# A tower of five layers on eight cores: the turn of the inverse's blocks moved ahead in VectorE's order, and its transfers shared between two queues

## Chip, cores, metric

One Trainium2 chip, eight NeuronCores, float32 data. Each core computes one of the eight batch entries, without exchange between cores. The metric is the device time in microseconds (us) of the slowest core. The engines are TensorE (PE; its weight loads are PEld), VectorE (DVE), ScalarE (ACT), GpSimd (POOL) and SyncE (SP), which issues most transfers.

## The reference, cut to what matters

For an input of 8 x 1 x 512 x 256 five layers follow each other, each with a residual: softmax attention, a gated delta layer with a squared ReLU behind it, a mixture of experts, a long convolution, and a low-rank feed-forward layer. The change touches the second:

```
def step(Sst, inp):                      # 512 steps, 8 heads of 128 x 128
    q_t, k_t, v_t, a_t, b_t = inp
    Sst = Sst * a_t[..., None, None]
    kv = jnp.einsum('bhd,bhde->bhe', k_t, Sst)
    delta = (v_t - kv) * b_t[..., None]
    Sst = Sst + jnp.einsum('bhd,bhe->bhde', k_t, delta)
    o_t = jnp.einsum('bhd,bhde->bhe', q_t, Sst) * scale
    return (Sst, o_t)
...
gate = (h @ Wg).reshape(b, s, H, DV)
o = rms_norm(o) * o_norm_w * jax.nn.silu(gate)
return o.reshape(b, s, H * DV) @ Wo
...
x = x + h
m = ln_scale * rms_norm(x)
y = jnp.square(jax.nn.relu(m @ W_fc)) @ W_proj
return x + y
```

## The kernel before

The delta stage (`delta_stage`) cuts the 512 steps into four tiles (t = 0 to 3) of 128. Within a tile the recurrence becomes products of matrices with the inverse of a 128 x 128 triangular matrix per head, eight heads at once. The stage has no planner: every engine runs one list of calls, in the order in which it is written, and semaphores tie the lists together. One tile goes through these steps:

- `key`, `query`, `project`: projections on TensorE, silu on ScalarE; `keys_turned`, `queries_turned` transpose them; `key_products` on TensorE and `decayed_products` (L1659) on VectorE make the matrix whose inverse is needed.
- The inverse starts with its 32 x 32 diagonal blocks. SyncE's `fetch_blocks(t)` writes them to memory and reads them back into `mblk`, one block per partition. `start_rows(t)` (L1677) sets `yrow`, and `solve_rows(t, first, end)` (L1686, L1687) does rows first to end, two VectorE instructions each, 31 rows in a tile. After the last row `rows_done` rises.
- SyncE's `place_rows(t)` waits for `rows_done`, stores the rows to memory with four transfers (L1283), waits until all have landed (`rows_out`), and fetches them with four transfers (L1291) to their places in `Y`, counted by `rows_in`. Each transfer has 32 KB. From tile 2 on the fetch also waits until the inverse of two tiles before has been used.
- `turn_blocks(t)` on VectorE (L1699) waits for `rows_in` and transposes three diagonal blocks into `T64`; `turned` rises. This is "the turn".
- Four levels (`level_a32`, `level_b32`, `level_a64`, `level_b64`) build the whole inverse from the blocks, each a group of small products on TensorE (L1948, L1959 and L1961, L1971, L1981) and a copy on ScalarE (L1405, L1412 and L1414, L1420, L1426).
- `deltas(t)` (TensorE L2012, ScalarE L1475 and L1481) uses the inverse; `state_steps`, `from_deltas` follow on TensorE, `next_state`, `outputs` on VectorE (L1725 to L1742). From tile 1 on `from_state(t)` and VectorE's `residues(t)` (L1714) come before `deltas(t)`. `scaled_values` (L1706) scales the values for them.
- `square_output` (ScalarE L1491), `output_sums` (VectorE L1749), a power on GpSimd and `gated` (L1758) finish the tile's output; `middle` (L1764 on), `hidden` (TensorE L2064) and `squared_hidden` (L1778), `down` and `row` are the layer behind it. Tile t's come one turn of the loop later, beside tile t+1.

ScalarE has, at the places that the change touches, `decay(2)` (two exponentials between two table loads), then `values(0)`, `level_a32(0)`; and after tile 0's `deltas(0)`: `project(V_, 1, Vs, (0,))`, `decay_rates(3)` (L1388, eight instructions), `project(V_, 1, Vs, (1,))`, `square_output(0)`, `decay(3)`, `level_a32(1)`. In TensorE's list the project calls, `decays(3)` and `level_a32(1)` stand in that order too. SyncE loads three weights of 1 MB each between `fetch_blocks(2)` and `place_rows(1)`.

Of the kernel before, what the change touches and what calls it, by code (L numbers as in the profile page):

```python
# [1052 lines left out]
def delta_stage(nc, w, ident, minus_half, resid, residual_norm, used, room, qkvg, wq_rooms, projections, experts,  # L1053
# [8 lines left out]
    G = GH // HG  # L1062
    N32 = 32
    KEPT = 3
    EXPERTS_AHEAD = 2
    WARM = 6
    K_, Q_, V_, G_ = range(4)
    last = NT - 1
    with ExitStack() as ctx:
# [164 lines left out]
        def diagonal(p):  # L1234
            return slice(N32 * p, N32 * (p + 1))
# [6 lines left out]
        def cut_rest(eng, n, turn):  # L1242
            for k, cols in enumerate(cuts(n)):
                eng.wait_ge(hi_done, turn + k)
                eng.tensor_tensor(wq_lo[n][:, :, cols], wq_whole(n)[:, :, cols], wq_hi[n][:, :, cols].bitcast(F32),
                                  ALU.subtract).then_inc(wq_cut[n], 1)

        @block.sync
        def _(sp):
            for to, name in ((wab, "wab"),):  # L1250
                sp.dma_start(to[:, :, :], w[name].rearrange("(c p) n -> p c n", p=P)).then_inc(weights_in, 16)
            sp.dma_start(dtb[:, :], w["dtb"].partition_broadcast(P)).then_inc(weights_in, 16)
            sp.dma_start(alog[:, :], w["alog"].partition_broadcast(P)).then_inc(weights_in, 16)
            sp.dma_start(upto[:, :], w["upto"]).then_inc(weights_in, 16)
            sp.dma_start(beyond[:, :], w["beyond"]).then_inc(weights_in, 16)
            sp.dma_start(ones[:, :], w["ones"]).then_inc(weights_in, 16)
            sp.dma_start(past[:, :], w["past"]).then_inc(weights_in, 16)
            stored_taps.store(sp, taps)
            projections.load(sp, w, G_)
            stored_taps.wait(sp)  # L1260
            for c in range(ND):
                fb[c].wait_full(sp, ("RT", c))
            projections.load(sp, w, V_)
            sp.dma_start(yinit[:, :, :], w["yinit"]).then_inc(masks_in, 16)
            sp.dma_start(onw[:, :], w["onw"].rearrange("o e -> e o")).then_inc(masks_in, 16)

            def fetch_blocks(t):
                sp.wait_ge(mp_done, t + 1)
                for b in range(4):
                    sp.dma_start(blocks[t, :, b, :, :].rearrange("h j i -> j h i"),  # L1270
                                 mps[t % KEPT][diagonal(b), :, 0, diagonal(b)]).then_inc(blocks_out, 16)
                sp.wait_ge(blocks_out, (t + 1) * 4 * 16)
                if t >= 2:
                    sp.wait_ge(rows_done, t - 1)
                for par in range(4):
                    sp.dma_start(mblk[diagonal(par), t % 2, :, :], blocks[t, :, :, :, :].rearrange("h b j i -> (h b) j i"))\
                      .then_inc(blocks_in[t % 2], 16)

            def place_rows(t):
                sp.wait_ge(rows_done, t + 1)  # L1280
                across = rows[t, :, :, :, :].rearrange("h b (s q) i -> (h b) s q i", q=4)
                for par in range(4):
                    sp.dma_start(across[:, :, par, :], yrow[diagonal(par), :, :]).then_inc(rows_out, 16)  # L1283
                sp.wait_ge(rows_out, (t + 1) * 4 * 16)
                if t == 0:
                    sp.wait_ge(zeros_done, 1)
                if t >= 2:
                    for k in range(G):
                        stb[k].wait_full(sp, ("W", t - 2, k))
                for b in range(4):  # L1290
                    sp.dma_start(Y[diagonal(b), t % 2, :, diagonal(b)],  # L1291
                                 rows[t, :, b, :, :].rearrange("h r i -> r h i")).then_inc(rows_in, 16)

            fetch_blocks(0)
            fetch_blocks(1)
            place_rows(0)
            fetch_blocks(2)
            for f in range(2):
                fb[f].wait_full(sp, ("proj", Q_, last, f))
            for k, (to, name) in enumerate(((wo, "Wo"), (wfc, "Wfc"), (wproj, "Wproj"))):  # L1300
                sp.dma_start(to[:, :, :], w[name].rearrange("(c p) n -> p c n", p=P)).then_inc(late_in[k], 16)
            place_rows(1)
            fetch_blocks(3)
            place_rows(2)
            place_rows(3)
            sp.wait_ge(r_done, last)
            for k in range(G):
                stb[k].wait_full(sp, ("W", last, k))
            for e in range(EXPERTS_AHEAD):
                experts.load(sp, w, e)  # L1310
# [30 lines left out]
        def _(act):  # L1341
# [49 lines left out]
            def decay(t):  # L1391
                if t > 0:
                    act.preload_act_table_set("exp_and_others")
                    act.wait_ge(mp_done, t)
                for k in range(G):
                    bank, h = of_tri(("decay", t, k))
                    h.wait_full(act, ("decay", t, k))
                    act.activation(heads(E, k), split(bank), ACT.Exp).then_inc(h.free, 1)
                act.preload_act_table_set("silu_and_others")
# [37 lines left out]
            def values(t):  # L1437
                values_free(t)
                project(V_, t, Vs)
# [103 lines left out]
            turn("kT", 2)  # L1543
            query(3)
            decay(2)
            values(0)
            level_a32(0)
            turn("qT", 3)
# [6 lines left out]

            deltas(0)
            values_free(1)
            project(V_, 1, Vs, (0,))
            decay_rates(3)
            project(V_, 1, Vs, (1,))  # L1560
            square_output(0)
            decay(3)
# [34 lines left out]
        def _(dve):  # L1597
# [237 lines left out]
            reduce_square(Q_, 3)  # L1835
            start_rows(1)
            decayed_products(2)
            solve_rows(1, 0, 3)
            turn_blocks(0)
            scaled_values(0)  # L1840
            solve_rows(1, 3, LAST_ROW)

            next_state(0)
            outputs(0)
            scale_keys(3)
            output_sums(0)
            start_rows(2)
            solve_rows(2, 0, 4)
            scaled_values(1)
            gated(0)  # L1850
            turn_blocks(1)
            solve_rows(2, 4, 22)
            decayed_products(3)

            for t in range(1, NT):
                residues(t)
                if t == 1:
                    solve_rows(2, 22, LAST_ROW)
                if t == 2:
                    solve_rows(3, 18, LAST_ROW)  # L1860
                middle(t - 1)
                if t < last:
                    next_state(t)
                outputs(t)
                output_sums(t)
                if t < last:
                    turn_blocks(t + 1)
                if t == 1:
                    start_rows(3)
                    solve_rows(3, 0, 4)  # L1870
                squared_hidden(t - 1)
                gated(t)
                if t < last:
                    scaled_values(t + 1)
                row(t - 1)
                if t == 1:
                    solve_rows(3, 4, 18)
# [1148 lines left out]
```

## Time and profile before

| | us |
|---|---|
| median of 3 runs | 549.29 (546.85 to 568.28) |
| profiled execution | 550.03 |
| span of its slowest core, 5 | 548.2 |
| spans of the others | 534.6 to 544.2 |
| PE, DVE, ACT, POOL busy on core 5 | 462.4, 311.0, 278.4, 213.6 |

The profiled execution is one run; its span goes from the first to the last instruction of a core, and 1.8 us of the time lie outside it. Rows below are of one core and give times from the start of that core's span; "x4" means that four instructions are merged into the row, with the time from the start of the first to the end of the last. In brackets stands how long the engine sat idle before, and who ended that. "SPq" and "ACTq" are transfers that the queues of SyncE and ScalarE issue; their duration is that of the issue, not of the transfer.

### The profile page before, as it was taken

What the parts mean: (1) busy time and instruction counts of PE and PEld (TensorE: products, weight loads), DVE (VectorE), ACT (ScalarE), POOL (GpSimd) and SP (SyncE); (2) the same over time, 40 slices, a digit from 0 to 9 for tenths busy, and PEclk for the clock granted to TensorE, in tenths of its full rate; (3) what the DMA queues carried; (4) which work ended last, traced back from release to release, by engine and by line L of the source; (5) the groups of instructions that cost most, each with busy time, mean ns of one, the idle gap of its engine ahead of it and who ended that gap; (6) DMA issues with size and microseconds to landing.
All of it is one profiled execution on the core that took longest, in us unless ns stands there. A gap on an engine that the chain in (4) does not pass through costs nothing. (4 is left out here: it accounts for less than half of the span.)

```text
span 548.2 us, 7916 instructions; the slowest of 8 cores (534.6 to 548.2 us)
## 1 busy us (share of the span) xinstructions
PE 462.4 (84%) x2890; PEld 348.3 (64%) x2890; DVE 311.0 (57%) x750; ACT 278.4 (51%) x491; POOL 213.6 (39%) x157
## 2 busy tenths in 40 slices
PE   6846738899699795949989799879999999998977
PEld 4412213337577574737968688767788888896742
DVE  0773615336466789787768733644945555456511
ACT  1488587651746993555444334227555455441042
POOL 6299999970206101010010100276985553103400
PEclk8855957859579997898999989999999999998978
DMA  5476230100070122710300102006386131000001
GB/s 131 164 181 110 53 156 2 43 0 1 18 206 5 45 49 53 246 20 2 64 6 1 20 1 106 0 9 222 93 261 238 31 77 34 1 2 1 1 1 38
DMA packets 38477, 36.89 MB, mean 67 GB/s; under 512 B 22691, under 2 KB 29454, under 8 KB 38438
## 3 DMA queue, kind: packets, MB, share of 16 engines
q1 hardware_dynamic: 38070, 35.79, 23.1%
q10 hardware_dynamic: 368, 0.59, 0.4%
q8 instruction: 23, 0.38, 0.3%
q14 instruction: 16, 0.13, 0.1%
HBM read 30.67 MB, written 5.28 MB: 66 GB/s over the span
## 5 line engine op out<-in xcount | busy, mean ns | idle before, releaser
L810 DVE TENSOR_REDUCE maxima<-scores 128x2 f32<-128x1024 f32 x32 | 38.1, 1220 | 36.8 <-PE scores L864 36.8
L1321 POOL TENSOR_TENSOR ro<-osum,minus_half 128x8 f32<-128x8 f32 x4 | 6.5, 1636 | 129.5 <-DVE osum L1750 129.5
L739 ACT ACTIVATE probs<-scoresT 128x512 f32<-128x512 f32 x64 | 34.7, 595 | 16.5 <-PE scoresT L889 13.1
L889 PE MATMUL scoresT<-qstack,kstack 64*128 64x512 f32 x64 | 26.6, 640 | 19.0 <-ACT probs L739 14.3
L2437 DVE SCALAR_TENSOR_TENSOR pre<-m_ups,b,up 128x512 f32<-128x512 f32 (+1 forms) x27 | 20.1, 745 | 39.5 <-ACT up L2345 39.1
L2345 ACT ACTIVATE up<-m_ups,b 128x512 f32<-128x512 f32 (+1 forms) x27 | 18.5, 685 | 44.4 <-PE m_ups L2517 44.4
L889 PEld LDWEIGHTS scoresT<-qstack,kstack 64*128 64x128 f32 x64 | 12.4, 253 | 33.4 <-ACT probs L739 26.4
L1350 ACT ACTIVATE qkvg<-g_front 128x512 f32<-128x512 f32 x32 | 18.6, 598 | 25.0 <-PE g_front L1899 24.9
L864 PE MATMUL scores<-kstack,qstack 64*128 64x512 f32 x64 | 20.5, 635 | 11.3 <-DVE maxima L810 5.5
L1686 DVE TENSOR_TENSOR ytmp<-yrow,mblk 128x60 f32<-128x60 f32 (+24 forms) x124 | 26.3, 212 | 5.0 <-DMA mblk<-g_blocks 0.3
L1687 DVE TENSOR_TENSOR yrow<-yrow,ytmp 128x60 f32<-128x60 f32 (+24 forms) x124 | 26.2, 211 | 4.3
L899 PE MATMUL heads<-probs,vones 128*32 128x256 f32 x256 | 28.1, 527 | 0.0
L1317 POOL TENSOR_TENSOR rk<-norm,minus_half 128x8 f32<-128x8 f32 x4 | 6.6, 1639 | 53.1 <-DVE norm L1639 53.1
L2424 DVE TENSOR_TENSOR m_hT_lo<-pre,m_hT_hi 128x512 fp32r<-128x512 f32 (+1 forms) x27 | 23.1, 856 | 7.3 <-ACT pre L2331 7.3
L2511 PE MATMUL m_ups<-m_XT_hi,vg_hi 128*128 128x512 f32 (+1 forms) x60 | 24.1, 402 | 1.5 <-DVE pre L2437 0.8
L864 PEld LDWEIGHTS scores<-kstack,qstack 64*128 64x128 f32 x64 | 7.8, 240 | 26.7 <-DVE maxima L810 15.1
L2511 PE MATMUL m_ups<-m_XT_hi,vg_lo 128*128 128x512 f32 (+1 forms) x60 | 23.6, 393 | 0.0
L2285 POOL TENSOR_TENSOR m_rest_lo<-w,m_rest_hi 128x512 fp32r<-128x512 f32 (+1 forms) x12 | 12.9, 1095 | 23.8 <-ACT m_rest_hi L2339 23.8
L1025 POOL TENSOR_TENSOR vg_lo<-qkvg,vg_hi 128x352 fp32r<-128x352 f32 x20 | 20.7, 1063 | 0.4
L2495 PE MATMUL m_outs<-m_rest_hi,m_hT_hi 128*128 128x256 f32 (+1 forms) x72 | 20.5, 284 | 0.0
L2495 PE MATMUL m_outs<-m_rest_hi,m_hT_lo 128*128 128x256 f32 (+1 forms) x72 | 20.3, 282 | 0.0
L2495 PE MATMUL m_outs<-m_rest_lo,m_hT_hi 128*128 128x256 f32 (+1 forms) x72 | 20.1, 280 | 0.0
(404 smaller groups left out, 1341.8 us busy)
## 6 DMA issues: line engine op xcount, KB each, us to landing
qkvg<-in_w SPq DMA_DIRECT2D x9, 704.0 KB, 6.5
w<-in_w2a SPq DMA_DIRECT2D x9, 256.0 KB
staged<-qk_hi SPq DMA_DIRECT2D x8, 256.0 KB, 5.5
mblk<-g_blocks SPq DMA_DIRECT2D x16, 128.0 KB, 2.7
inv<-in_inv SPq DMA_DIRECT2D x1, 2048.0 KB, 13.3
staged<-qk_lo SPq DMA_DIRECT2D x4, 256.0 KB, 5.5
room<-in_Wk SPq DMA_DIRECT2D x1, 1024.0 KB, 7.1
room<-in_Wq SPq DMA_DIRECT2D x1, 1024.0 KB, 9.1
```

The source lines that it names most:

```text
L739: act.activation(probs[:, n % RING, i, :], scoresT[:, i % 2, :], ACT.Exp, scale=0.25)\
L810: dve.tensor_reduce(maxima[:, t, 2 * p:2 * p + 2], scores[:, 2 * (u % 2):2 * (u % 2) + 2, :], AXX, ALU.max).then_inc(score_free, 1)
L864: mm = pe.matmul(scores[:, 2 * (u % 2) + j, :], qstack[rows, p, t * P:(t + 1) * P], kstack[rows, p, :], start=True, stop=True)
L889: pe.matmul(scoresT[:, i % 2, :], kstack[rows, p, t * P:(t + 1) * P], qstack[rows, p, :], start=True, stop=True).then_inc(scoreT_full, 1)
L899: mm = pe.matmul(heads[32 * i:32 * i + 32, g % 2, cols], vones[:, t, 4 * g + i, :], probs[:, n % RING, i, cols], start=(t == 0 and half == ...
L1025: ins = pool.tensor_tensor(self.lo[e % self.RING][:, i, c, :], self.whole[e % 2][:, i, c, :], self.hi[e % self.RING][:, i, c, :].bitcast(F ...
L1686: inv(dve, dve.tensor_tensor(ytmp[:, 0:r, 0:n], known, coupling, ALU.mult))
L1687: inv(dve, dve.tensor_tensor(yrow[:, 0:r, j + 1:], yrow[:, 0:r, j + 1:], ytmp[:, 0:r, 0:n], ALU.subtract))
L2424: dve.tensor_tensor(hT_lo[0:s, e % 2, m, :], pre[0:s, k, :], hT_hi[0:s, e % 2, m, :].bitcast(F32), ALU.subtract).then_inc(hid_done, 1)
L2437: dve.scalar_tensor_tensor(out=pre[0:s, k, :], in0=ups[0:s, k, 1, :], scalar=b13[0:s, e, 1, m:m + 1], in1=up[0:s, k, :], op0=ALU.add, op1= ...
L2495: mm = pe.matmul(outs[:, k, j // 2, (j % 2) * D:(j % 2 + 1) * D], a[0:rows, k, m, j * P:(j + 1) * P], b[0:rows, m, :], start=(m == 0 and i ...
L2511: pe.matmul(ups[0:s, k, i, :], a[e % weights.RING][:, i, c, cols], XT_hi[:, c, :], start=(c == 0 and a is weights.hi), stop=False)
```

## The change

`place_rows` is split into `store_rows` and `fetch_rows`, which take the engine and the list of blocks. For tiles 0 and 1 (`SHARED = 2`) SyncE stores and fetches blocks 0 and 1, ScalarE blocks 2 and 3. Each fetch waits until all four stores have landed. In VectorE's list `turn_blocks` moves ahead: for tile 0 before the first three rows of tile 1; for tile 1 before `scaled_values(1)`, `output_sums(0)`, four rows of tile 2 and `gated(0)`, with `start_rows(2)` before it; for tiles 2 and 3 before `output_sums`. Rows 16 to 21 of tile 2 move from before `decayed_products(3)` to behind `residues(1)`.

```diff
+        def store_rows(eng, t, parts):
+            eng.wait_ge(rows_done, t + 1)
+            across = rows[t, :, :, :, :].rearrange("h b (s q) i -> (h b) s q i", q=4)
+            for par in parts:
+                eng.dma_start(across[:, :, par, :], yrow[diagonal(par), :, :]).then_inc(rows_out, 16)
+
+        def fetch_rows(eng, t, parts):
+            eng.wait_ge(rows_out, (t + 1) * 4 * 16)
+            if t == 0:
+                eng.wait_ge(zeros_done, 1)
+            if t >= 2:
+                for k in range(G):
+                    stb[k].wait_full(eng, ("W", t - 2, k))
+            for b in parts:
+                eng.dma_start(Y[diagonal(b), t % 2, :, diagonal(b)],
+                              rows[t, :, b, :, :].rearrange("h r i -> r h i")).then_inc(rows_in, 16)
...
             def place_rows(t):
...
+                halves = (0, 1) if t < SHARED else range(4)
+                store_rows(sp, t, halves)
+                fetch_rows(sp, t, halves)
...
@@ ScalarE
             decay(2)
+            store_rows(act, 0, (2, 3))
+            fetch_rows(act, 0, (2, 3))
             values(0)
...
             deltas(0)
             values_free(1)
+            store_rows(act, 1, (2, 3))
             project(V_, 1, Vs, (0,))
             decay_rates(3)
+            fetch_rows(act, 1, (2, 3))
             project(V_, 1, Vs, (1,))
...
@@ VectorE
             decayed_products(2)
-            solve_rows(1, 0, 3)
             turn_blocks(0)
             scaled_values(0)
-            solve_rows(1, 3, LAST_ROW)
+            solve_rows(1, 0, LAST_ROW)

             next_state(0)
             outputs(0)
             scale_keys(3)
+            start_rows(2)
+            turn_blocks(1)
+            scaled_values(1)
             output_sums(0)
-            start_rows(2)
             solve_rows(2, 0, 4)
-            scaled_values(1)
             gated(0)
-            turn_blocks(1)
-            solve_rows(2, 4, 22)
+            solve_rows(2, 4, 16)
             decayed_products(3)
...
                 residues(t)
                 if t == 1:
-                    solve_rows(2, 22, LAST_ROW)
+                    solve_rows(2, 16, LAST_ROW)
...
                 outputs(t)
-                output_sums(t)
                 if t < last:
                     turn_blocks(t + 1)
+                output_sums(t)
```

## Rows read from the trace of the kernel before

**Rows 1.** VectorE in order of time, core 5, tile 0: start, duration, instruction
```profile
211.54 2.48 DVE L1659 TENSOR_TENSOR room<-g_tri,E 128x512 f32<-128x512 f32 x4
...
215.52 1.33 DVE L1699 STREAM_TRANSPOSE T<-Y 32x256 f32<-32x256 f32 x3
```

**Rows 2.** SyncE's queue in order of time, core 5: start, duration, transfers
```profile
206.16 2.50 SPq L1283 DMA_DIRECT2D g_rows<-yrow  x4
...
210.09 1.80 SPq L1291 DMA_DIRECT2D Y<-g_rows  x4
...
231.99 2.47 SPq L1283 DMA_DIRECT2D g_rows<-yrow  x4
...
235.87 3.24 SPq L1291 DMA_DIRECT2D Y<-g_rows  x4
...
268.16 2.47 SPq L1283 DMA_DIRECT2D g_rows<-yrow  x4
...
272.04 1.79 SPq L1291 DMA_DIRECT2D Y<-g_rows  x4
```

**Rows 3.** From issue to landing: stores, then the fetches of tile 0, of tile 1
```profile
g_rows<-yrow SPq DMA_DIRECT2D x8, 32.0 KB, 2.0
...
DMA to landing us min/median/max: 2.9/3.0/3.0
...
DMA to landing us min/median/max: 1.8/2.6/3.4
```

**Rows 4.** Both queues issuing at once, core 5, attention stage
```profile
17.35 2.54 ACTq L605 DMA_DIRECT2D kstack<-qk_hi  x4
...
17.98 1.12 SPq L605 DMA_DIRECT2D qstack<-qk_lo  x2
```

**Rows 5.** ScalarE in order of time, core 5, tiles 0 and 1
```profile
207.02 1.28 ACT L1399 ACT_TABLE_LOAD   x1
...
232.95 2.46 ACT L1388 ACTIVATE gu<-upto,g 128x128 f32<-128x128 f32 x8
...
241.28 1.28 ACT L1399 ACT_TABLE_LOAD   x1
```

**Rows 6.** VectorE in order of time, core 5, tiles 1 and 2
```profile
238.90 1.22 DVE L1749 TENSOR_REDUCE osum<-sq 128x8 f32<-128x1024 f32 x1 [0.79 <-ACT sq L1491]
...
245.59 1.32 DVE L1699 STREAM_TRANSPOSE T<-Y 32x256 f32<-32x256 f32 x3
...
246.94 0.21 DVE L1686 TENSOR_TENSOR ytmp<-yrow,mblk 128x54 f32<-128x54 f32 x1
...
253.13 0.23 DVE L1686 TENSOR_TENSOR ytmp<-yrow,mblk 128x75 f32<-128x75 f32 x1
...
261.67 2.16 DVE L1714 SCALAR_TENSOR_TENSOR RU<-g_state,minus_eg,qkvg 128x128 f32<-128x128 f32 x8 [0.27 <-PE g_state L1991]
...
270.39 0.42 DVE L1764 TENSOR_TENSOR X<-g_front,norm_x 128x256 f32<-128x256 f32 x1 [2.32 <-PE g_front L2049]
...
278.36 1.33 DVE L1699 STREAM_TRANSPOSE T<-Y 32x256 f32<-32x256 f32 x3
```

**Rows 7.** TensorE in order of time, core 5: idle before and its releaser in brackets
```profile
246.97 1.07 PE L1948 MATMUL g_tri<-T,room 32*32 32x32 f32 x32 [7.51 <-DVE T L1699]
...
264.95 1.95 PE L2012 MATMUL g_state<-RU,Y 128*128 128x128 f32 x16
...
280.36 3.84 PE L2064 MATMUL g_front<-MT,wfc 128*128 128x128 f32 x32
...
314.71 0.69 PE L1948 MATMUL g_tri<-T,room 32*32 32x32 f32 x32 [2.36 <-DVE T L1699]
...
315.33 5.47 PE L2064 MATMUL g_front<-MT,wfc 128*128 128x128 f32 x32
```

**Rows 8.** TensorE on core 7, the hidden layer of tile 0
```profile
272.15 5.46 PE L2064 MATMUL g_front<-MT,wfc 128*128 128x128 f32 x32
```

**Rows 9.** Stretches: PE, PEld, DVE, ACT, POOL busy, then granted clock, DMA share, GB/s
```profile
316.00:318.00 2.00, 2.00 (x12) 2.00 (x11) 0.00 (x0) 0.21 (x1) 0.00 (x0) 0.50 0.00 0
```

More of the change, by code:

```diff
@@ L1065, in delta_stage @@
     EXPERTS_AHEAD = 2
+    SHARED = 2
     WARM = 6
@@ L1279, in place_rows @@
             def place_rows(t):
[L1280 to L1292, printed above, removed]
+                halves = (0, 1) if t < SHARED else range(4)
+                store_rows(sp, t, halves)
+                fetch_rows(sp, t, halves)
             fetch_blocks(0)
```

## The prediction, made before the result was known

> **What bounds the kernel now.** All times are us of core 5, the slowest, unless said otherwise. I first read the page's forty slices: no engine is full over the whole span, so the question is which wait ends last in the stretch that the change touches. I then read the delta stage engine by engine in order of time. In tile 1 TensorE stands idle for 7.51 until the turned blocks arrive [rows 7], while VectorE is busy with other things: between the output sums at 238.90 and the turn of tile 1's blocks at 245.59 it does the sums, four rows of tile 2, the scaling of the values and the gating [rows 6]. The rows that the turn needs were fetched by then: the last of four fetches was issued about 238.7 (235.87 plus 3.24, less one issue of 0.45) and landings there took 1.8 to 3.4 [rows 2, 3], so about 240.5 to 241. The turn waits for its place in VectorE's order, not for data. In tile 0 the same thing is small: the last fetch is issued at 211.4 and lands 3.0 later, 214.4, and the turn starts at 215.52 [rows 1 to 3]. After tile 1 VectorE still has slack: it waits before it starts tile 0's middle part at 270.39, whereas the store of tile 2's rows, released when its rows end, began at 268.16 [rows 2, 6]. What bounds this stretch is therefore the loop turn, TensorE levels, residues, and from tile 2 on TensorE and VectorE take turns with little slack.
>
> **Tile 0's turn, three rows earlier.** The three rows between the decayed products (211.54 plus 2.48 gives 214.02) and the turn leave it free at about 214.2 [rows 1]. The data are there at 214.4 if the landing stays at 3.0. The turn is 1.1 sooner. It buys nothing by itself: the state update of tile 0 on VectorE stands behind all 31 rows of tile 1, whose work is unchanged. On the contrary, VectorE now waits 0.2 to 0.6 for the fetch, and the rows of tile 1 end at about 232.4 in place of 232.0. What hides TensorE's part is that wait for the rows. I take +0.4.
>
> **The shared queues, tile 0.** Four stores cost SyncE 2.50, four fetches 1.80 [rows 2]. The trace of before has a place where both queues issue strided transfers at once: ScalarE's four took 2.54 while SyncE issued two in 1.12 within it [rows 4], about 0.6 each on both, so the issues run side by side. But ScalarE is still in its second table load until 208.30 (207.02 plus 1.28) [rows 5]. If its issues keep their place behind that, its second store starts at 208.9, later than SyncE's fourth in before (208.1). The stores land at 210.9, the last fetch starts at 211.6 and lands at 214.6. Sharing gains nothing here, from -0.2 (if landings shrink) to +1 (if they stretch like the longest, 3.4 [rows 3]). ScalarE stands for about 4 in this, with the silu of tile 0's values behind it; VectorE needs those after 215.5, so this is covered by some 2. The restart of the row buffer at 211.2 needs the stores landed: 0.2 to 0.3 of cover, up to 1 if that is gone.
>
> **The shared queues, tile 1.** Released at 232.4, each queue issues two stores and the last lands at 232.4 + 0.6 + 2.0 = 235.0, against about 236 with four in a row. SyncE's two fetches follow. ScalarE's come after its own stores (1.3), half a projection (0.6) and the eight decay rates, 2.46 [rows 5]: 232.4 + 1.3 + 0.6 + 2.5 = 236.8. Its second starts at 237.4 and with the median landing of 2.6 [rows 3] the rows are in at 240.0, where SyncE alone would give about 240.7. I have no row for a fetch on ScalarE's queue in this stage: bounds are 238.3 (nothing ahead of it delays the issue, 235.1 plus 0.6 plus 2.6) and 240.8 (landing 3.4). I take 240.0, since nothing in this trace shows a transfer that overtakes work of ScalarE.
>
> The Trainium skill, page "Perfetto Trace Analysis", section "DMA Instruction — HWDGE (DVE, Sync)", says that the descriptor generator is shared and locked for exclusive use while one queue issues. By that the two pairs would take their issue times one after the other and the sharing would save none of the 0.6 to 1.2 per hop; the trace does not agree, since in rows 4 both queues issue at their usual pace at the same time.
>
> **Tile 1's turn, moved ahead.** VectorE reaches the sums at 238.90 - 0.79 = 238.1 [rows 6], and the copy of 0.3 that restarts the rows now stands before the turn, so it is ready at about 238.4 and waits 1.6 for the fetch. The turn starts at 240.0 instead of 245.59, 5.6 sooner. From there VectorE does what it did between 238.90 and 246.94, less the copy, 7.7; then twelve rows (246.94 to 253.13, 6.2) [rows 6]; then the decayed products of tile 3, 2.5 by the row of tile 2 [rows 1], plus 0.3 of handing over: residues(1) start at 256.7 against 261.67, 5.0 sooner. Does TensorE with ScalarE keep up? In before they need 14.7 from the first level (246.97) to residues(1), the first part of it at the low clock. From 241.4 that is 256.1; ScalarE's decay(3), which ended at 242.6 (second table load at 241.28 [rows 5]), moves to about 243.5 by its fetches and holds the first copy back 1.1, and with an idle of about 2 in place of 7.5 the clock should stay up, which gives 1 to 2 back. The two paths are level to within 1.
>
> **Six rows moved behind residues(1).** The rows of tile 2 ahead of the products are now 16, not 22. Six rows are 3.1 at 0.52 each (6.19 for twelve) [rows 6]. Before the residues that shortens VectorE's path, and is in the sum above. Behind them, fifteen rows take 4.3 + 3.1 = 7.4 (the nine ran from 263.8 to the store at 268.16 [rows 2, 6]). Residues end at 258.9, so the rows of tile 2 end at 266.3, 1.9 sooner than before. TensorE's deltas(1) start at 258.9 instead of 264.95 [rows 7], 6.0 sooner, and would let the middle part start at 264.4; it waits for the rows instead and starts at 266.3, 4.1 sooner than 270.39. VectorE takes the place of TensorE as the bound there.
>
> **Tiles 2 and 3: turn ahead of the sums.** The turn of tile 2 needs its rows: from the first store to the landing of the last fetch is 3.9 + 1.4 + 2.2 = 7.5 (268.16 to 272.04, 1.34 of issue, landing) [rows 2]. 266.3 + 7.5 = 273.8 against 278.36 [rows 6]: 4.6 sooner, with VectorE idle for over 2 ahead of it. The sums of tile 1 fall behind the turn; the power on GpSimd that follows them has the whole hidden layer as cover. For tile 3 the turn would move at most 1.3 but waits for its own rows, which are in only when it starts today: 0 to 0.2. Everything after the turn of tile 2 is the same work in the same order, so the shift of 4.6 carries to the end. It is the sum: -4.6, with bounds of -6.6 (rows in at 238.3 and a clock that gives 0.3 back) and -3.6 (landings at 3.4).
>
> **The clock.** After an idle of 2.36 ahead of tile 3's first level [rows 7], core 5 ran at 0.50, TensorE's lower level of 1.2 GHz [rows 9], and the hidden layer took 5.47 instead of 3.84 [rows 7]. On core 7 that happened one tile earlier, 5.46 [rows 8], and not in the next tile; the eight cores show seven such falls, never two on one core. The change lengthens TensorE's idle before tile 2's level from 1.76 to about 3. I take it that the fall moves or stays single, at no cost, and price a second one at 5.47 - 3.84 = 1.6.
>
> **Rivals.** (A) ScalarE's transfers don't stay behind its queued work. Then tile 1's rows are in at 238.3, when VectorE is ready, and the path to the rows of tile 2 is 1.7 shorter: -6.3, 543.0. For it: the eight rates need nothing that is late; against: in this trace ScalarE's transfers always follow a wait on its own last result, so nothing shows it. The Trainium skill, "Perfetto Trace Analysis", "DVE / Act Engine Instruction", says that the sequencer pushes an instruction into a queue and goes on, and by it this rival is what happens; no row of before tests it. (B) The longer idle before tile 2 costs a second fall of the clock: -4.6 + 1.6 = -3.0, 546.3. For it: six of eight cores fell after 2.3 to 2.6 of idle, one of eight after 1.76; against: none fell twice. (C) Slower. The burst-like levels of tile 1, which now run with waits for ScalarE between them, let the clock fall at the first level, again before tile 3's key products, and a third time before tile 2. Three falls of 1.6 are 4.9 and end at -4.6 + 4.9 = +0.3, 549.6; it decides from the third fall on. Against: the hidden layer right after tile 2's level ran at its short time, 3.84 [rows 7]. (D) The order of VectorE alone does it all, and the queues give nothing: this is the case for tile 0 in my sum and 0.7 of tile 1's; it would give -3.9, 545.4, inside the forecast.
>
> **How the numbers follow.** The profiled execution took 550.03, of which 548.2 is the span; 550.03 - 4.6 = 545.4. The median shown is 549.29, 0.7 lower, so the forecast is 544.7. Chances: forecast with D 0.38, A 0.33, B 0.24, C 0.05. The range takes in A, B and the bounds of the landings, with 1.5 for the spread between runs (546.85 and 549.29 without the one at 568.28): 540.8 to 548.8. A measurement of this kernel tells about 2% from no change, 11 us; no case reaches that. Faster by over 2%: 0.04; within: 0.94; slower: 0.02.
>
> **What the changed profile would show.** Right: TensorE's wait before the first level of tile 1 shrinks from 7.5 to 2 or 3 and its clock stays at 1.00 there; VectorE idles 1 to 2 ahead of tile 1's turn and over 2 ahead of tile 2's; middle part 0 follows the last row of tile 2 without a gap; residues(1) 5 sooner relative to the last row of tile 1. ScalarE's stores of tile 0 start after its table load (if they start at the same time as SyncE's, A holds) and its fetches of tile 1 after the decay rates. Wrong: a hidden layer of 5.4 in both tile 0 and tile 1, TensorE held at residues(1) by its own levels, or landings over 3.4 in tile 1.

## The result, and the profile after

| | before | after |
|---|---|---|
| median | 549.35 (546.85 to 568.28, 4 runs) | 543.88 (538.95 to 548.67, 4 runs) |
| ratio to before, 95% interval | | 0.9887 (0.9842 to 0.9932) |
| profiled execution, span of its slowest core | 550.03, 548.2 (core 5) | 542.05, 540.3 (core 6) |

Forecast 544.7, measured 543.88: faster by 1.1%, under the 2% bound. In some executions of any of these kernels one die runs at a lower clock and the time is longer (568.28 is one): the medians hold all executions, the ratios only the others. To see where, I took on each of the eight cores the distance from the first store of tile 0's rows to landmarks of the stage, and the median over the cores. (The absolute times of two executions can't be subtracted: the stages ahead of this one, which are the same, ended 2.8 apart.)

| distance from the first store, us | before | after | shift |
|---|---|---|---|
| turn of tile 0 / 1 | 9.4 / 39.6 | 8.1 / 31.8 | -1.3 / -7.8 |
| residues(1) | 56.0 | 48.5 | -7.5 |
| last row of tile 2 (its first store) | 62.4 | 58.2 | -4.2 |
| middle(0) | 64.7 | 58.2 | -6.5 |
| turn of tile 2 / 3 | 72.6 / 107.8 | 67.0 / 104.1 | -5.6 / -3.7 |
| middle(3), the stage's last | 150.3 | 145.8 | -4.5 |

**ScalarE's transfers did not stay behind its work.** Rows of the slowest core of after, 6, answer to [rows 2, 5]. First ScalarE's timeline around tile 0's last row, then around tile 1's:

```profile
203.18 1.28 ACT L1401 ACT_TABLE_LOAD   x1
203.65 1.52 ACTq L1253 DMA_DIRECT2D g_rows<-yrow  x2
204.47 1.09 ACT L1406 ACTIVATE E<-g_tri 128x512 f32<-128x512 f32 x2
205.57 1.28 ACT L1407 ACT_TABLE_LOAD   x1
...
229.59 1.42 ACTq L1253 DMA_DIRECT2D g_rows<-yrow  x2
231.06 0.60 ACT L1358 ACTIVATE qkvg<-g_front 128x512 f32<-128x512 f32 x1 [1.98 <-issue]
231.56 0.97 ACT L1396 ACTIVATE gu<-upto,g 128x128 f32<-128x128 f32 x3
232.41 0.36 ACTq L1263 DMA_DIRECT2D Y<-g_rows  x1
232.43 0.68 ACT L1396 ACTIVATE gu<-upto,g 128x128 f32<-128x128 f32 x2
232.80 0.48 ACTq L1263 DMA_DIRECT2D Y<-g_rows  x1
233.02 0.98 ACT L1396 ACTIVATE gu<-upto,g 128x128 f32<-128x128 f32 x3
```

In ScalarE's list the stores of tile 0 stand behind two table loads (203.18 and 205.57) and the two exponentials between them; they were issued during the first load. The fetches of tile 1 stand behind all eight decay rates, and were issued after three. SyncE's queue on the same core:

```profile
203.65 1.24 SPq L1253 DMA_DIRECT2D g_rows<-yrow  x2
...
206.69 0.82 SPq L1263 DMA_DIRECT2D Y<-g_rows  x2
...
232.40 0.84 SPq L1263 DMA_DIRECT2D Y<-g_rows  x2
...
261.73 2.51 SPq L1253 DMA_DIRECT2D g_rows<-yrow  x4
...
266.12 3.04 SPq L1263 DMA_DIRECT2D Y<-g_rows  x4
```

The queues start together at 203.65. SyncE's two stores take 1.24, about half of what its four take alone (2.51 at 261.73), ScalarE's two take 1.52 beside them. Store to fetch falls from 3.9 [rows 2] to 3.0. How long the fetches then take to land, of tile 0, tile 1 and tile 2 in this order:

```profile
DMA to landing us min/median/max: 3.5/3.6/4.4
...
DMA to landing us min/median/max: 1.9/2.0/2.4
...
L1263 SPq DMA_DIRECT2D Y<-g_rows x4: 322/451/1686, 266.1 to 268.7; - x4
...
DMA to landing us min/median/max: 1.8/2.3/3.2
```

Tile 0's landings lengthen (3.0 before [rows 3]), tile 1's don't. One of the four issues of tile 2 took 1.686 where the median is 0.451 (the counts of that row are ns).

VectorE on the same core, against [rows 1, 6]; the bracket is the idle time before and its releaser:

```profile
211.72 1.33 DVE L1711 STREAM_TRANSPOSE T<-Y 32x256 f32<-32x256 f32 x3 [0.22 <-DVE room L1671]
...
235.38 1.33 DVE L1711 STREAM_TRANSPOSE T<-Y 32x256 f32<-32x256 f32 x3 [0.89 <-DMA Y<-g_rows]
...
252.10 2.16 DVE L1726 SCALAR_TENSOR_TENSOR RU<-g_state,minus_eg,qkvg 128x128 f32<-128x128 f32 x8 [0.21 <-DVE room L1671]
...
261.47 0.18 DVE L1699 TENSOR_TENSOR yrow<-yrow,ytmp 128x8 f32<-128x8 f32 x1
261.80 0.42 DVE L1776 TENSOR_TENSOR X<-g_front,norm_x 128x256 f32<-128x256 f32 x1
...
270.62 1.33 DVE L1711 STREAM_TRANSPOSE T<-Y 32x256 f32<-32x256 f32 x3 [3.68 <-DMA Y<-g_rows]
```

Tile 1's turn now waits 0.89 for data and not for its place. Residues(1) follow VectorE's own products, middle(0) follows the last row of tile 2 without a gap: VectorE is the bound there. Ahead of tile 2's turn it stands for 3.68. TensorE on the same core, against [rows 7], and then two stretches of it, the length first and the rest as in [rows 9]:

```profile
236.77 0.69 PE L1959 MATMUL g_tri<-T,room 32*32 32x32 f32 x32 [0.26 <-DVE T L1711]
...
272.00 1.06 PE L1959 MATMUL g_tri<-T,room 32*32 32x32 f32 x32 [4.38 <-DVE T L1711]
273.00 5.92 PE L2075 MATMUL g_front<-MT,wfc 128*128 128x128 f32 x32
...
309.54 0.69 PE L1959 MATMUL g_tri<-T,room 32*32 32x32 f32 x32 [2.45 <-DVE T L1711]
310.16 3.84 PE L2075 MATMUL g_front<-MT,wfc 128*128 128x128 f32 x32
```

```profile
268.00:272.00 4.00, 0.00 (x0) 0.00 (x0) 1.32 (x4) 0.85 (x3) 0.00 (x0) 0.82 0.16 25
273.00:275.00 2.00, 2.00 (x13) 2.00 (x10) 1.73 (x10) 0.75 (x2) 1.52 (x1) 0.50 0.00 0
```

The idle time of 7.51 is down to 0.26, and one of 4.38 stands a tile later. Behind it the granted clock is 0.50, the lower level of 1.2 GHz, and tile 0's hidden layer takes 5.92. That layer is long on all eight cores (5.46 to 6.19; before on core 7 alone [rows 8]), while tile 1's hidden layer, long on six cores before [rows 7], is back at 3.84 on seven. In tile 1 itself the clock now stays up: the granted clock from the first level to just behind the residues (34 to 50 from the first store, before 41 to 58) is 1.00 on all eight cores, where it was 0.82 to 0.90 before.

### The profile page after: what moved, and what is told of

Its sections match the earlier page's. It is cut to its first block and busy times, and to the rows that moved or that the text cites. A ratio compares the mean times of both kernels' runs of the same rounds, so it can differ in the third digit from the quotient of the medians.

```text
span 540.3 us, 7917 instructions; the slowest of 8 cores (527.5 to 540.3 us)
## 1 busy us (share of the span) xinstructions
PE 461.6 (85%) x2890; PEld 346.2 (64%) x2890; DVE 310.8 (58%) x750; ACT 278.3 (52%) x491; POOL 213.6 (40%) x157
## 5 line engine op out<-in xcount | busy, mean ns | idle before, releaser
L2448 DVE SCALAR_TENSOR_TENSOR pre<-m_ups,b,up 128x512 f32<-128x512 f32 (+1 forms) x27 | 20.1, 746 | 39.6 <-ACT up L2356 39.3
L1358 ACT ACTIVATE qkvg<-g_front 128x512 f32<-128x512 f32 x32 | 18.6, 595 | 26.9 <-PE g_front L1910 24.8
L864 PE MATMUL scores<-kstack,qstack 64*128 64x512 f32 x64 | 21.3, 660 | 12.1 <-DVE maxima L810 5.3
L1698 DVE TENSOR_TENSOR ytmp<-yrow,mblk 128x60 f32<-128x60 f32 (+24 forms) x124 | 26.2, 212 | 4.6
L1699 DVE TENSOR_TENSOR yrow<-yrow,ytmp 128x60 f32<-128x60 f32 (+24 forms) x124 | 26.2, 211 | 4.3
```

What stands on the lines that cost most here:

```text
L864: mm = pe.matmul(scores[:, 2 * (u % 2) + j, :], qstack[rows, p, t * P:(t + 1) * P], kstack[rows, p, :], start=True, stop=True)
L1698: inv(dve, dve.tensor_tensor(ytmp[:, 0:r, 0:n], known, coupling, ALU.mult))
L1699: inv(dve, dve.tensor_tensor(yrow[:, 0:r, j + 1:], yrow[:, 0:r, j + 1:], ytmp[:, 0:r, 0:n], ALU.subtract))
L2448: dve.scalar_tensor_tensor(out=pre[0:s, k, :], in0=ups[0:s, k, 1, :], scalar=b13[0:s, e, 1, m:m + 1], in1=up[0:s, k, :], op0=ALU.add, op1= ...
```

## The experiments

Times of runs that went together share their runs of the kernel before: median 549.25 for the first four kernels, 552.7 for the next four, 550.16 for the last three. "Distance" is as in the table above, read from one profiled execution of each kernel; the kernel with all tiles shared, run twice, gave 140.1 and 139.5 for middle(3), so a difference of less than about 1 there is weak evidence. The times alone tell few of these kernels from each other. The first two split the change.

**VectorE's order alone** (`SHARED = 0`, ScalarE's calls taken out).

```diff
-    SHARED = 2
+    SHARED = 0
...
-            store_rows(act, 0, (2, 3))
-            fetch_rows(act, 0, (2, 3))
...
-            store_rows(act, 1, (2, 3))
...
-            fetch_rows(act, 1, (2, 3))
```

> The changed order on VectorE, with SyncE alone storing and fetching all rows. Landmarks are counted from the first store of tile 0's rows, medians of eight cores: before, the turn of tile 1 stands at 39.6 and the last tile's middle part at 150.3; in the changed kernel at 31.8 and 145.8. Theory 1 (the order gives the gain, sharing adds the part by which tile 1's rows land sooner): four stores and four fetches in a row need about 3.9 + 1.4 + 2 to 3, so the turn of tile 1 stands at 33.3 to 34.3, residues(1) at about 50.5 instead of 48.6, the last middle part at 147 to 148, time 545 to 546. Theory 2 (sharing gives nothing): 31.8, 48.6 and 145.8, time 544.

Measured 545.57, ratio 0.9948 (0.991 to 0.9987). Distances: turn(1) 33.7, residues(1) 50.5, middle(3) 146.7. VectorE on core 5, its slowest:

```profile
239.15 1.33 DVE L1707 STREAM_TRANSPOSE T<-Y 32x256 f32<-32x256 f32 x3 [2.84 <-DMA Y<-g_rows]
```

The order gives 3.6 of the stage's 4.5, and tile 1's turn then waits 2.84 for its rows. The second queue brings that turn 1.9 sooner (33.7 to 31.8). At middle(3) 0.9 of it is left, which is little more than the same kernel differs by when run twice.

**The queues alone** (the change, with VectorE's list of before).

```diff
+            solve_rows(1, 0, 3)
             turn_blocks(0)
             scaled_values(0)
-            solve_rows(1, 0, LAST_ROW)
+            solve_rows(1, 3, LAST_ROW)
...
+            output_sums(0)
             start_rows(2)
+            solve_rows(2, 0, 4)
+            scaled_values(1)
+            gated(0)
             turn_blocks(1)
-            scaled_values(1)
-            output_sums(0)
-            solve_rows(2, 0, 4)
-            gated(0)
-            solve_rows(2, 4, 16)
+            solve_rows(2, 4, 22)
...
-                    solve_rows(2, 16, LAST_ROW)
+                    solve_rows(2, 22, LAST_ROW)
...
+                output_sums(t)
                 if t < last:
                     turn_blocks(t + 1)
-                output_sums(t)
```

> The shared queues with VectorE's order of before. Theory 1: the rows of tile 1 land about 2 sooner, but the turn keeps its place in VectorE's order, at 39.6, and the last middle part stays at 150.3: time 549, as before. Theory 2 (the sooner landing is worth something by itself, through rows of tile 2 or ScalarE): the turn of tile 1 at 38 or sooner, time 547. Theory 3 (ScalarE's issues delay its own work): the last middle part 1 to 2 later, time 551.

Measured 549.33, ratio 1.0004 (0.9963 to 1.0044); turn(1) at 39.6, middle(3) at 150.2, as before. The turn of tile 1 on core 6 has no bracket, so it waits for nothing:

```profile
244.08 1.32 DVE L1711 STREAM_TRANSPOSE T<-Y 32x256 f32<-32x256 f32 x3
```

Rows that come sooner are worth nothing while the turn waits for its place. The queues can pay only once the order has made the data the bound.

**The six rows back ahead of the products.**

```diff
-            solve_rows(2, 4, 16)
+            solve_rows(2, 4, 22)
...
-                    solve_rows(2, 16, LAST_ROW)
+                    solve_rows(2, 22, LAST_ROW)
```

> The changed kernel with rows 16 to 21 of tile 2 ahead of the products again (22 rows before, 9 behind residues(1)). Theory 1: VectorE has no idle time in that stretch, so the rows of tile 2 end where they did (store at 58.1 from the first store), and the turn of tile 2, which waits for their landing, stays at 67; residues(1) move from 48.6 to 51.7 and TensorE's idle before tile 2's first level shrinks from 4.4 to about 1.5, so that the clock falls less often there. Last middle part 145 to 146.5, time 543 to 545. Theory 2 (the six rows moved behind residues(1) are a part of the gain): everything from residues(1) on is 3.1 later, last middle part 148.9, time 547.

Measured 539.28, ratio 0.9857 (0.9784 to 0.993); middle(3) at 143.3, 2.5 sooner than in the change, although residues(1) come 3.0 later (51.5). TensorE on core 4, its slowest:

```profile
270.83 0.69 PE L1959 MATMUL g_tri<-T,room 32*32 32x32 f32 x32
...
305.63 0.95 PE L1959 MATMUL g_tri<-T,room 32*32 32x32 f32 x32 [2.17 <-DVE T L1711]
306.51 5.12 PE L2075 MATMUL g_front<-MT,wfc 128*128 128x128 f32 x32
```

On this core there is no idle time ahead of tile 2's level (up to 1.24 on the others), since TensorE comes later to it; the hidden layer of tile 0 takes 3.84 on all eight cores. But the fall comes back a tile later: the hidden layer of tile 1 is long on six of eight (5.07 to 5.47). And the turn of tile 2 comes at 65.2, 1.8 sooner: the stores land 0.5 sooner behind their issue, and the long fetch issue is there on one core instead of six. Two things differ, then, the clock and the landing of the rows. The landmarks share out the 2.5: 1.8 is there at the turn of tile 2, 1.8 more at that of tile 3 (100.5), and behind it 1.2 is given back. Filling the idle time, further down, shows what the clock does by itself.

**All four tiles shared.**

```diff
-    SHARED = 2
+    SHARED = 4
...
                     values_free(t + 1)
+                    store_rows(act, t + 1, (2, 3))
                     project(V_, t + 1, Vs, (0,))
+                    fetch_rows(act, t + 1, (2, 3))
```

> The changed kernel with tiles 2 and 3 shared as well: ScalarE stores its half after deltas(t), before half a projection, and fetches behind it. Theory 1 (the turn of tile 2 now waits for the landing, 8.9 after the first store of its rows): stores take 1.2 less and fetches 0.9 less, so the turn of tile 2 stands at about 65 instead of 67.0, and tile 3's about 1 sooner on top; last middle part at 143, time 541. If the shorter idle keeps the clock up, 1.6 more. Theory 2 (TensorE's own work bounds there by now, or ScalarE is late for its half): 145.8, time 544.

Measured 536.96, ratio 0.9808 (0.9756 to 0.986). Turns of tiles 2 and 3 at 64.4 and 98.8, middle(3) at 140.1, 2.9 sooner than expected. The hidden layer of tile 0 is long on 4 of 8 cores, that of tile 1 on none. Run again with the last two kernels below:

> The kernel with all tiles shared, as run before (ratio 0.981 of the kernel before, last middle product at 140.1), for a comparison with the other two on the same chip. Expected: 139.8 to 140.5, ratio 0.978 to 0.986; if its hidden layer of tile 0 takes 5.46 or more on most cores, up to 141.

Measured 540.22, ratio 0.9795 (0.9766 to 0.9824), middle(3) at 139.5, a little sooner than expected; the hidden layer of tile 0 is long on 2 of 8 cores. Sharing tiles 2 and 3 takes 5.7 to 6.3 from the stage, a part of it because the clock falls on fewer cores.

**Both together.** `SHARED = 4` and the six rows back.

> The changed kernel with both of the edits that made it faster together: all four tiles' rows are shared between the two queues, and solve_rows(2, 4, 22) stands ahead of decayed_products(3) again. Theory: the two gains are of different places. The rows put back keep TensorE's clock up at the hidden layer of tile 0 (3.84 on all cores, where the shared kernel has 5.46 to 6.15 on 4 of 8), and the sharing brings the rows of tiles 2 and 3 in sooner. Median distance from the first store of tile 0's rows to the last middle product: 143.3 with the rows back, 140.1 with all shared; together 138 to 140, time 534 to 536. Rival: both take the same slack (the wait of the turn of tile 2 for its rows), so that together they give what the better one gives alone, 140 to 141 and 537.

Measured 545.93, not 534 to 536, ratio 0.9867 (0.9792 to 0.9941); middle(3) at 142.0, not 138 to 140. The hidden layer of tile 0 is short on seven cores, as expected, yet the turn of tile 2 is at 67.0. The expectation missed, and so did the rival (the same slack taken twice), which says 140 to 141. The rows point at ScalarE's fetches, and the last kernel below tests that: SyncE's fetches of tile 2 on core 6, then ScalarE's timeline.

```profile
254.08 0.82 SPq L1263 DMA_DIRECT2D Y<-g_rows  x2
```

```profile
257.50 0.60 ACT L1358 ACTIVATE qkvg<-g_front 128x512 f32<-128x512 f32 x1 [6.03 <-PE g_front L1912]
257.58 0.82 ACTq L1263 DMA_DIRECT2D Y<-g_rows  x2
```

The stores had landed at 254.08. ScalarE's two fetches stand behind an eviction which waits 6.03 for TensorE, and go out 0.08 after it starts. TensorE is late, as I read it, because VectorE did six rows more ahead of its residues.

**The idle time filled.** The change, with 24 transposes without use ahead of TensorE's wait for the turned blocks of tile 2; the result is untouched.

```diff
             def level_a32(t):
-                pe.wait_ge(turned, t + 1)
                 out, hand = of_tri(("a32", t))
                 hand.wait_free(pe, ("a32", t))
+                if t == 2:
+                    for i in range(24):
+                        pe.transpose(out[:, 0:P], ident[:, :], ident[:, :])
+                pe.wait_ge(turned, t + 1)
```

> The changed kernel with 24 additional 128x128 transposes of the identity on TensorE, ahead of its wait for the turned blocks of tile 2, into a PSUM tile that the products behind the wait overwrite: added work without use, the result is untouched. Theory: the hidden layer of tile 0 takes 5.46 to 6.19 on all cores of the changed kernel because the clock is down there after TensorE's idle time ahead of the 32-level products of tile 2 (3.1 to 4.7). With the idle time filled the hidden layer takes 3.84, and the median distance from the first store to the last middle product falls from 145.8 to 144.0 to 144.5; the time by some 1.5 to 542. Rival: what is lost in this stretch is lost to VectorE's six more rows behind the residues of tile 1, not to the clock: the distance stays at 145.5 to 146.5 even where the hidden layer takes 3.84.

Measured 547.38 beside 552.7 (quotient of the medians 0.9904; no interval was had). Turn(2) at 66.5, turn(3) at 101.3, middle(3) at 143.4. TensorE on core 1:

```profile
266.00 2.78 PE L1958 MATMUL g_tri<-ident 128*128 128x128 f32 x24
270.39 0.69 PE L1962 MATMUL g_tri<-T,room 32*32 32x32 f32 x32 [1.61 <-DVE T L1711]
271.01 3.84 PE L2078 MATMUL g_front<-MT,wfc 128*128 128x128 f32 x32
...
305.22 1.07 PE L1962 MATMUL g_tri<-T,room 32*32 32x32 f32 x32 [2.21 <-DVE T L1711]
306.21 6.53 PE L2078 MATMUL g_front<-MT,wfc 128*128 128x128 f32 x32
```

The hidden layer of tile 0 takes 3.84 on all cores, and with VectorE's list as in the change the stage ends 2.4 sooner. So the fall behind the idle time does cost the change that much, and the rival, which keeps 145.5 to 146.5, falls. The time doesn't show it: 547.38 is no less than the 546.84 of the next kernel, run beside it, whose stage ends at 145.6.

That the stage ends where it does with the rows back (143.3) is in part a coincidence. Here 0.5 is there at the turn of tile 2 and 2.3 more at that of tile 3, with 0.4 given back; with the rows back it was 1.8, 1.8 and 1.2. So the clock doesn't explain all that the rows back gave: the sooner landing, whose cause stays open, had the larger part.

The cores of these runs also give a fall's price by themselves, as the time from a tile's turn to the next residues:

| hidden layer | turn(2) to residues(2) | turn(3) to residues(3) |
|---|---|---|
| 3.84 | 18.6 (before, 7 cores) | 16.6 (after, 7 cores) |
| 5.46 | 20.2 (before, core 7; after, 4 cores) | 18.2 (before, 6 cores) |
| 5.92 to 6.19 | 21.0 to 21.3 (after, 4 cores) | |
| 6.53 | | 19.8 (core 1 above) |

A fall costs 1.6, and 2.4 to 3.2 where the hidden layer takes 5.9 or more. (With the six rows back the 18.6 is 18.6 to 19.3, the clock being up.) In after the four longer ones stand behind idle times of 4.38 to 4.71, the 5.46 behind 3.08 to 4.35. The length of the idle time doesn't settle it, though: the 6.53 above stands behind 2.21, and with VectorE's order alone 6.11 stands behind 3.05. What the longer ones share is that the level ahead of them was slow already (about 1.06 instead of 0.69): the clock had fallen before it. And a fall that is avoided at tile 0 can come back a tile later: in this kernel on four cores.

**The sums first again** (tiles 1 and 2).

```diff
+                output_sums(t)
                 if t < last:
                     turn_blocks(t + 1)
-                output_sums(t)
```

> The changed kernel with VectorE's output sums of tiles 1 and 2 ahead of the turns of tiles 2 and 3 again. Theory: the turn of tile 2 waits 3.7 for its rows' landing, and the sums of 0.7 lie in that wait: the distances of turn 2 and turn 3 stay at 67.0 and 104.1 (within 0.3), the last middle product at 145.8, and the time is the changed kernel's, 543 to 545. Rival: the sums wait for TensorE's outputs of tile 1, which come later than the rows' landing; then turn 2 comes 0.7 or more later, and the time is 1 to 2 above the changed kernel's.

Measured 546.84 beside 552.7 (0.9894, no interval either), turns at 66.8 and 104.1, middle(3) at 145.6: no difference, as the theory has it. VectorE on core 0 shows the sums inside the wait:

```profile
266.21 1.22 DVE L1761 TENSOR_REDUCE osum<-sq 128x8 f32<-128x1024 f32 x1 [1.18 <-ACT sq L1499]
268.43 1.33 DVE L1711 STREAM_TRANSPOSE T<-Y 32x256 f32<-32x256 f32 x3 [0.80 <-DMA Y<-g_rows]
```

**ScalarE's fetch of tile 1 two calls later.**

```diff
-            fetch_rows(act, 1, (2, 3))
             project(V_, 1, Vs, (1,))
             square_output(0)
+            fetch_rows(act, 1, (2, 3))
```

> The changed kernel with ScalarE's two fetches of tile 1's rows two steps further back in its program, behind the second half of the values and the squares of tile 0's output. Theory (a queue's issue waits for its semaphore and not for the work queued on the engine ahead of it): they are still issued as soon as the rows have landed, 232.4 to 233.3 in a profile as of the changed kernel, and turn 1 stays at 31.8 after the first store, at most 32.2. Rival (an issue waits until the engine has done what stands ahead of it): the squares end at 235.4, the fetches are issued at 235 to 236, land 1.8 to 3.0 later, and turn 1 comes at 34.5 to 36; the stage ends 2 to 4 later.

Measured 550.62 beside 552.7 (no interval was had); turn(1) at 34.3, middle(3) at 147.7. Neither theory as written. ScalarE on core 3, its slowest:

```profile
233.67 2.44 ACT L1396 ACTIVATE gu<-upto,g 128x128 f32<-128x128 f32 x8
236.65 0.60 ACT L1358 ACTIVATE qkvg<-g_front 128x512 f32<-128x512 f32 x1 [0.54 <-PE g_front L1910]
236.74 0.81 ACTq L1263 DMA_DIRECT2D Y<-g_rows  x2
237.14 1.05 ACT L1499 ACTIVATE sq<-O 128x1024 f32<-128x1024 f32 x1
```

The fetch stands behind the squares (237.14) and goes out before they start; so it doesn't wait for work. But it goes out 0.09 after the start of the eviction at 236.65, which waits for TensorE; so it does wait for the waits ahead of it in the list. Both halves are needed to read the runs: in the change no such wait lies between ScalarE's stores and fetches of tile 1 that ends later than the rows' landing.

**ScalarE's fetches ahead of the evictions**, with `SHARED = 4`.

```diff
                     store_rows(act, t + 1, (2, 3))
-                    project(V_, t + 1, Vs, (0,))
                     fetch_rows(act, t + 1, (2, 3))
+                    project(V_, t + 1, Vs, (0,))
```

> The kernel with all tiles shared (rows not put back), with ScalarE's fetches of tiles 2 and 3 ahead of its evictions of the values. Theory: there the fetch of tile 2 was issued only 0.3 later than SyncE's, that of tile 3 1.4 later: turn 2 stays at 64.2 to 64.5, turn 3 comes 0.5 to 1.3 sooner, the last middle product at 139 to 139.8; time as of the kernel with all shared within 1. Rival: an eviction of the values that now waits behind ScalarE's wait for the rows delays TensorE's deltas, and the last middle product comes later than 140.1.

Measured 539.71, ratio 0.9805 (0.9763 to 0.9846). Distances: turns 63.6 and 96.3, middle(3) 137.6, the shortest stage of all kernels, 12.7 under before. That is more than the expectation of 139 to 139.8: turn(2) moved 0.8 where none was expected, turn(3) 2.5 where 0.5 to 1.3 was. The rival's delay doesn't show. No hidden layer is long on any core. VectorE on core 3, its slowest, then TensorE:

```profile
264.67 0.42 DVE L1778 TENSOR_TENSOR X<-g_front,norm_x 128x256 f32<-128x256 f32 x1
270.03 1.33 DVE L1713 STREAM_TRANSPOSE T<-Y 32x256 f32<-32x256 f32 x3 [0.22 <-DMA Y<-g_rows]
```

```profile
271.42 0.69 PE L1961 MATMUL g_tri<-T,room 32*32 32x32 f32 x32 [0.50 <-DVE T L1713]
272.04 3.84 PE L2077 MATMUL g_front<-MT,wfc 128*128 128x128 f32 x32
```

**The same, with the six rows back.**

> The kernel with all tiles shared and the six rows back, with ScalarE's fetches of tiles 2 and 3 ahead of its evictions of the values instead of behind the first one. Theory: in the run before, ScalarE's two fetches of tile 2's rows were issued at 64.5 after the first store instead of at 61, since they stand behind an eviction that waits for TensorE's values, and those stand behind the deltas that VectorE's six rows delay. Ahead of it they are issued with SyncE's at 61; the turn of tile 2 comes at 64.0 to 64.8 instead of 67.0, the last middle product at 138.5 to 140 instead of 142.0, and the time is 0.97 to 0.98 of the kernel before. Rival: VectorE, which has six rows more to do ahead of the residues of tile 1, turns tile 2 no earlier than in the run before, or what it gains is given back at tile 3: last middle product 141 to 142.

Measured 540.23, ratio 0.9805 (0.9771 to 0.9839); turns 64.9 and 98.4, middle(3) 139.6. ScalarE's fetches now go out with SyncE's at 60.9, not 3.5 behind them, and the turn of tile 2 comes 2.2 sooner than in the kernel with both edits, the stage's end 2.4 sooner. So the place of the fetches was what held that kernel up; middle(3) is as expected, the ratio (0.9805) just above the expected 0.97 to 0.98. But the stage is 2.0 longer than without the rows back: once tile 2's rows are fetched early and the clock stays up, the move of the six rows behind the residues is a gain, as its place on VectorE's path says. In the change it was a loss, for reasons elsewhere: TensorE's clock and the later landing. The three last kernels can't be told apart by their times (0.9795 to 0.9805).

## Why the prediction was right, and where it was not

**The stage.** The sum said -4.6; middle(3) moved by -4.5. The whole time moved by 1.1%, which is -6.2 with an interval of -3.7 to -8.7, and the stage's share lies inside. The profiled executions differ by some 3 more behind middle(3) (189.1 against 192.1, medians of the cores). That part of the program is the same in all kernels here and varied from 185.6 to 199.2 over their cores; I don't count it to the change. That the sum fits is partly luck: its terms missed in both directions.

**Tile 0's turn: right.** 1.3 sooner against 1.1, and worth nothing: tile 1's rows ended at 25.9 instead of 25.8, not 26.2. "Sharing gains nothing here" holds too (8.1 without sharing as well), for another reason. The stores were shared from the first moment, so the fetch went out 0.9 sooner, and its landing took 3.5 to 4.4 instead of 3.0.

**Tile 1's turn: mis-sized, by the step "ScalarE's come after ... the eight decay rates".** I put the rows' arrival at 7.6 behind the last row (232.4 to 240.0); the turn came 5.9 behind its first store, 7.8 sooner and not 5.6. That is rival A (6.3), which I gave 0.33 as nothing in before showed such a transfer. TensorE's wait there is 0.26, not the 2 or 3 I named as a sign. It was a matter of what the list contains: with ScalarE a transfer waits for the waits ahead of it and not for the work. The Trainium skill, page "Perfetto Trace Analysis", section "DVE / Act Engine Instruction", which has the sequencer push an instruction to a queue and go on, agrees with the rows at 203.65 and 232.41. The Trainium skill, same page, section "DMA Instruction — HWDGE (DVE, Sync)", has the descriptor generator locked for exclusive use by the queue that issues, and by that one queue's stores would wait for the other's. The rows at 203.65 don't agree: both start at the same moment and take 1.24 and 1.52 for two, 1.52 for all four, where SyncE's four alone take 2.51.

**From the turn to the middle part: right.** Turn(1) to residues(1) was put at 16.7 and took 16.7; residues(1) to middle(0) at 9.6, and took 9.7. VectorE took TensorE's place as the bound, as forecast, and the only error is the one carried over from the turn.

**Tile 2's rows: mis-sized.** I took 7.5 from the first store to the turn; it was 8.8. 0.5 of it is the wait for the stores (4.4 instead of 3.9), the rest the one long issue. I had read this term on core 5, the one core of before whose fetches of tile 2 had no long issue (1.79); its fetches of tile 1 had one (3.24 [rows 2]), at no cost there. This took back 1.3 of the 2.2 gained at the turn.

**The clock: the place right, the price not.** "The fall moves or stays single" describes seven of eight cores; core 4 fell twice, as in rival B. But it does not move at no cost. Every core had a fall at tile 0, and four of these cost 2.4 to 2.7 instead of 1.6: there the clock was down ahead of the level already. The idle time was 3.1 to 4.7, where I had reckoned 3. From turn(2) to middle(3) the change is 1.1 slower than before. With the idle time filled and the fall at tile 0 gone, the stage ends 2.4 sooner.

**The six rows.** I counted their move as a gain up to residues(1) and a new bound at middle(0). I didn't ask what TensorE does with a head start it can't use: it stood idle ahead of tile 2's level, waiting for rows that came no sooner, and lost its clock there. Undone, the move gives 2.5, of which about 0.6 is the clock's once tile 1's falls are counted, and the rest is the sooner landing at tile 2.

**Rivals C and D.** On no core of any kernel are three hidden layers long. D is half right: alone the queues give nothing (1.0004), and the order alone gives 3.6, beside 4.5 with both; I had 3.9 and 4.6.

## What to carry to other kernels

Before you bring data sooner, find out whether the consumer waits for data or for its turn in the list: here the second queue was worth 0 with the old order, 0.9 with the new one, and 8 more (145.8 to 137.6, some 2 of it by the clock) once it was used where the engine did wait for data. Put a transfer on a working engine's queue ahead of the next wait in its list; what work stands ahead of it matters little. And where a move gives an engine a head start, look for the next thing that it must wait for: here an idle TensorE paid for it again in the work behind it (1.6 to 3.2 a fall).

## What the runs showed of the hardware

- ScalarE's transfers were issued while five decay rates that stand ahead of them in the list had still to run (232.41), and during the first of two table loads (203.65), but 0.08 to 0.09 after the start of an eviction that had waited for TensorE (257.58, 236.74). In this kernel each wait is an instruction of its own in the list, so these runs don't tell whether it is the wait or the waiting instruction that holds them.
- Issuing isn't free for the engine: ScalarE stood for 1.98 around two stores of 1.42 (231.06, "issue").
- After idle times of 3.1 to 4.7 ahead of tile 2's level the hidden layer behind it was long on all eight cores of the change, after up to 0.83 on none (the last two kernels). Between these it varied: in before on one core of eight after 1.76; with all tiles shared on one after 1.53 but not on another after 2.05; ahead of tile 3's level, after 2.1 to 2.7, on one to six of eight, by kernel. And with the late fetch two cores kept 3.84 after 3.0 and 3.2. So the idle time just ahead doesn't decide it alone; what else does stays open.
- A fetch of the same four transfers took 1.79 on some cores and up to 3.28 on others, through one issue of 1.7 in place of 0.45, with SyncE alone. In the kernels that share the fetches of tile 2 none was that long (0.82 for two). What causes it stays open, as does the wait for tile 2's stores, 3.9 before and with the six rows back, 4.4 in the change.
